# The keys of an attention layer stored head by head instead of token by token: contiguous evictions, and a stepped moving operand for the scores

## The chip, the cores and the metric

The kernel runs on one core of a Trainium2 chip. The metric is the device time of one execution in microseconds (us), as the median of several runs. Engines are called PE (TensorE matmul), PEld (TensorE weight load), DVE (VectorE), ACT (ScalarE), POOL (GpSimd) and SP (SyncE).

## The reference, cut to what matters

A patch embedding of 32 images of 36 tokens (1152 tokens, 192 features), one attention layer with 8 heads of 192 features each, and a mixture-of-experts layer, all in float32. The change touches the attention layer only:

```python
x2 = _layernorm(h)
q, k, v = split(x2 @ W_qkv + b_qkv)            # each reshaped to (b, 8, 36, 192)
energy = einsum('bhqd,bhkd->bhqk', q, k)
attn = softmax(energy, axis=-1) / sqrt(192)
out = einsum('bhal,bhlv->bhav', attn, v)
h = h + out.reshape(b, n, 8 * 192) @ W_proj + b_proj
```

Because (b, n, 1536) is reshaped straight to (b, 8, n, 192), a token's 1536 features are eight consecutive rows of 192, and a "head" of the reference is a run of 4.5 tokens. Nine tokens with 8 rows each make 72 rows, which are two such heads of 36 rows. The kernel computes a 72x72 block of scores for them, and masks the two quarters in which the heads would mix.

## The kernel before

The program has three stages: patch embedding with layer norm and v (until about 155 us of the span), attention (155 to 502 us), experts (from there on). The change lies in the second.

**Groups and the ring.** Attention works on four groups of G = 288 tokens. A group begins with 24 ring items: item i < 12 is a tile of q, item i >= 12 a tile of k. For each item PE makes five matmuls (line 87, called from 755) with a 128x128 stationary weight tile and 288 moving columns, into one of four PSUM banks, and an engine evicts the bank, with the bias added, into SBUF (`ring_item`, from line 800; the evictions' own lines are 814 for ACT, 914 for DVE). `OWNER` gives item i to ACT ("A") or DVE ("D"): items 0 to 7 all go to ACT, from item 8 on the two take turns, so that of the 12 items of k, ACT and DVE have six each and ACT has the last one. An item with i % 3 != 0 holds the first 128 features of one head and takes one eviction of 128x288 into `qm` or `km`; an item with i % 3 == 0 holds the remaining 64 features of two heads and takes two evictions of 64x288 into `qr` or `kr`. Before item i, PE waits until item i-4 has been evicted (`ring_free`).

The four arrays are laid out token by token, `[partition, G, HEADS]`: an eviction writes one head, so its 288 elements of 4 bytes lie 8 elements (32 bytes) apart. `qr` and `kr` have two more rows, which a DMA fills once with the mask (lines 678 and 679).

**Between ring and scores.** In groups 1 to 3, PE next transposes the previous group's tokens (lines 701, 704, two more ring items). Then it waits for the last evictions, and for the DMA that loads the group's v (`vp`, issued on SP's queue at line 670). SP issues that load behind the stores of the previous group's tokens, which wait for the previous group's layer norm on DVE.

**Scores and after.** A group has eight batches b of four blocks of 72x72. `scores(g, b)` makes, for each block, a float32 matmul of 128 features (line 713: stationary `qm`, 72 columns; moving `km`, 72 columns) and one of 64 features and the two mask rows (line 715: `qr`, `kr`). A float32 matmul is two LDWEIGHTS and two MATMUL instructions in the trace. So a batch has 16 MATMUL instructions, a group 128, the kernel 512. Both operands are contiguous runs of 72 elements, token by token with eight heads each.

DVE then takes maxima and subtracts, ACT takes exponentials, DVE sums and reciprocals (lines 924 to 938), POOL multiplies (876), PE transposes the probabilities (724), ACT copies them out (855), and `weigh` multiplies them with v (lines 735 and 736, 16 MATMUL instructions a batch), waiting until ACT has evicted the batch before (834 to 837). Scores run two batches ahead: PE's order is scores 0, 1, 2, transposes 0, scores 3, transposes 1, weigh 0, scores 4, transposes 2, weigh 1, and so on. From batch 6 on, parts of the output projection (line 87 from 746) come in between, and 60 matmuls of it close the group. Their stationary operand is one head of `oh`, `ol` or `os`, arrays that are laid out token by token as well: 96 columns that lie 8 elements apart.

Of the kernel before, what the change touches and what calls it, by code (L numbers as in the profile page):

```python
# [19 lines left out]
HEADS = 8  # L20
# [6 lines left out]
G = 288  # L27
# [5 lines left out]
DM, DR = 128, D - 128  # L33
# [4 lines left out]
NQK = 24  # L38
# [10 lines left out]
KB = DR + 2  # L49
# [3 lines left out]
def wait(eng, sem, value):  # L53

    if not isinstance(value, int) or value > 0:
        eng.wait_ge(sem, value)
# [100 lines left out]
def vit_moe_kernel(nc, xT, W1, b1, W2, b2, Wqp, bqk, Wv, bv, bp, blocks, gateT, Wgu, Wd, Wsgu, Wsd, out):  # L157
    with ExitStack() as ctx:
        def sb(name, shape, dt=F32):
            return ctx.enter_context(nc.sbuf_tensor(name, shape, dt))  # L160

        def sem(name):
            return ctx.enter_context(nc.semaphore(name))
# [60 lines left out]
        bqks = sb("bqks", [128, NQK])  # L224
# [6 lines left out]
        def load_raw(sp, c):  # L231
            cs = ds(c * WC, WC)
            wait(sp, s_spm, c)
            sp.dma_start(raw[0][:, 0:WC], Wqp[0:DM, cs]).then_inc(s_rawm, 16)
            wait(sp, s_spr, c)
            sp.dma_start(raw[1][0:DR, 0:WC], Wqp[DM:D, cs]).then_inc(s_rawr, 16)
            sp.dma_start(raw[1][DR:128, 0:WC], Wqp[DM:D, cs]).then_inc(s_rawr, 16)
# [351 lines left out]
        def items(g):  # L589

            return g * RING - 2 if not isinstance(g, int) or g > 0 else 0
# [19 lines left out]
        with ExitStack() as st:  # L611
# [5 lines left out]

            qm = sb("qm", [DM, G, HEADS])
            qr = sb("qr", [KB, G, HEADS])
            km = sb("km", [DM, G, HEADS])  # L620
            kr = sb("kr", [KB, G, HEADS])
            vp = sb("vp", [PAIR, VW + DR])
            ph = sb("ph", [DM, QKV], F32R)
            pl = sb("pl", [DM, QKV], F32R)
# [13 lines left out]
            s_blk = sem("s_blk")  # L638
# [24 lines left out]
            def bank(i):  # L663
                return B[RING_BANKS[i % 4]]

            @block.sync
            def _(sp):
                def load_v(g):
                    wait(sp, s_o, g * NB)
                    sp.dma_start(vp[:, 0:VW].rearrange("p (n d) -> p n d", d=D), v_dram[ds(g * G, G), :].rearrange(  # L670
                        "(n t) (j d) -> (t j) n d", t=9, j=HEADS)).then_inc(s_vin, 16)

                def store_x3(g):
                    sp.wait_ge(s_xtok, g * NT + NT)
                    for t in range(NT):
                        sp.dma_start(x3_dram[ds(g * G + t * T, T), :], xtok[:, t, :]).then_inc(s_x3out, 16)

                sp.dma_start(qr[DR:KB, :, :], blocks[0:2].rearrange("p (t j) -> p t j", j=HEADS)).then_inc(s_blk, 16)
                sp.dma_start(kr[DR:KB, :, :], blocks[2:4].rearrange("p (t j) -> p t j", j=HEADS)).then_inc(s_blk, 16)
                load_raw(sp, NQC)  # L680
                load_v(0)
                load_raw(sp, NQC + 1)
                with sp.Fori(0, NG - 1) as g:
                    store_x3(g)
                    load_v(g + 1)

            @block.tensor
            def _(pe):
# [18 lines left out]
                def scores(g, b):  # L707
                    if b >= NSB:
                        pe.wait_ge(s_sub, g * NB + b - NSB + 1)
                    for p in range(BP):  # L710
                        o = B[SCORE_BANKS[b % NSB]][0:PAIR, p * PAIR:(p + 1) * PAIR]
                        ts = slice((b * BP + p) * 9, (b * BP + p + 1) * 9)
                        pe.matmul(o, qm[:, ts, :].rearrange("p t j -> p (t j)"),  # L713
                                  km[:, ts, :].rearrange("p t j -> p (t j)"), start=True, stop=False)
                        ins = pe.matmul(o, qr[:, ts, :].rearrange("p t j -> p (t j)"),  # L715
                                        kr[:, ts, :].rearrange("p t j -> p (t j)"), start=False, stop=True)
                    ins.then_inc(s_e, 1)

                def turn_probs(g, b):
# [30 lines left out]
                def group(g):  # L750
# [12 lines left out]
                    for b in range(AHEAD):  # L763
                        scores(g, b)
                    for b in range(NB):
                        if b == 1 and not first:
                            pe.wait_ge(s_hsum, g)
                        if b + AHEAD < NB:
                            scores(g, b + AHEAD)
                        if b == 1 and not first:  # L770
                            pe.wait_ge(s_zero, 1)
                            logits(pe, B[1][:, 0:G], ds((g - 1) * G, G)).then_inc(s_rps, 1)
                        if b == NB - 2:
                            if first:
                                pe.wait_ge(s_spm, NQC + 2)
                                pe.wait_ge(s_spr, NQC + 2)
                            else:
                                pe.wait_ge(s_sc, g)
                            project(g, 0, 3, 0, HEADS // 2)
                        if b == NB - 1:  # L780
                            project(g, 0, 3, HEADS // 2, HEADS)
                        turn_probs(g, b)
                        if b >= 1:
                            weigh(g, b - 1)
# [15 lines left out]
            def ring_item(eng, g, i, evac):  # L800

                eng.wait_ge(s_qk, items(g) + i + 1)
                m, r = (qm, qr) if i < NQK // 2 else (km, kr)
                p, w = (i % 12) // 3, i % 3
                wait(eng, s_e, g * NB)
                if w > 0:
                    return evac(m[:, :, 2 * p + w - 1], bank(i)[:, 0:G], bqks[:, i:i + 1])
                evac(r[0:DR, :, 2 * p], bank(i)[0:DR, 0:G], bqks[0:DR, i:i + 1])
                return evac(r[0:DR, :, 2 * p + 1], bank(i)[DR:128, 0:G], bqks[DR:128, i:i + 1])

            @block.scalar
            def _(act):
# [26 lines left out]
                def group(g):  # L839
                    for i in range(NQK):  # L840
                        if OWNER[i] == "A":
                            ring_item(act, g, i, evac).then_inc(s_qka, 1)
                        if i == 3 and not isinstance(g, int):
                            root(g - 1)
                    if not isinstance(g, int):
                        x3_main(g - 1, NQK)
                    for b in range(AHEAD):
                        exps(g, b)
                    if isinstance(g, int):
                        high_parts(act, NQC, proj_parts, 0)  # L850
                    for b in range(NB):
                        act.wait_ge(s_at, g * NB + b + 1)
                        if not isinstance(g, int) or b >= 2:
                            act.wait_ge(s_o, g * NB + b - 1)
                        act.activation(pt[:, b % 2, :], B[4 + b % 2][0:PAIR, 0:BW], ACT.Copy,
                                       scale=float(D) ** -0.5).then_inc(s_atsb, 1)
                        if b + AHEAD < NB:
                            exps(g, b + AHEAD)
                        if b >= 1:
                            output(g, b - 1)  # L860
                        if b == 2 and isinstance(g, int):
                            high_parts(act, NQC + 1, proj_parts, 1)
                        if b == 1 and not isinstance(g, int):
                            act.wait_ge(s_rps, g)
                            act.activation(sel[:, ds((g - 1) * G, G)], B[1][0:E, 0:G], ACT.Sigmoid).then_inc(s_sc, 1)
                    output(g, NB - 1)
# [43 lines left out]
            def _(dve):  # L910
# [29 lines left out]
                def group(g, picks):  # L940
                    for i in range(NQK):
                        if OWNER[i] == "D":
                            ring_item(dve, g, i, evac).then_inc(s_qkd, 1)
                    if not isinstance(g, int) or g > 0:
                        x3_rest(g - 1, NQK)
                    for b in range(AHEAD):
                        centre(g, b)
                        sums(g, b)
                    for b in range(NB):
                        if b + AHEAD < NB:  # L950
                            centre(g, b + AHEAD)
                            sums(g, b + AHEAD)
                        if picks[b]:
                            dve.wait_ge(s_sc, 2)
                            first_picks.steps(picks[b])
# [526 lines left out]
```

## Time and profile before

| | us |
|---|---|
| median of 3 runs (782.23 to 787.82) | 785.66 |
| the profiled execution, its own time | 777.01 |
| its span, first to last instruction | 775.2 |
| PE busy in the span | 654.1 (84%) |
| PEld busy | 620.1 (80%) |
| DVE, ACT, POOL busy | 343.8, 258.5, 225.2 |

How to read it: the rows further down come from the one profiled execution, so sums are made against its 777.01 us. PEclk is the TensorE clock that was granted, 1.00 standing for 2.4 GHz and 0.50 for 1.2 GHz. A row "a/b/c" gives shortest, median and longest duration in ns. Matmuls overlap in the trace, so the distance between the starts of two matmuls, not the duration of one, is what a matmul costs PE.

### The profile page before, as it was taken

To read this page: it belongs to the slowest core of one execution; us is meant where nothing else is said; L and a number is where in the kernel's file an instruction comes from. 1 tells how busy PE (TensorE), PEld (TensorE's weight loads), DVE (VectorE), ACT (ScalarE), POOL (GpSimd) and SP (SyncE) were. 2 spreads that over 40 slices of the span, in tenths; PEclk is the share of its full clock that TensorE was granted. 3 is DMA by queue.
4 is the path that set the end of the run, shared out by engine and by line. 5 is a ranking of instruction groups with operands and counts; after the bars stand their busy time and mean duration, and the time that the engine had idled before them with its cause. 6 is when DMAs were issued, how large, how long until landed. Compare 5 with 4: busy or idle time off the path is not lost. (4 is left out here: it accounts for less than half of the span.)

```text
span 775.2 us, 12364 instructions
## 1 busy us (share of the span) xinstructions
PE 654.1 (84%) x4512; PEld 620.1 (80%) x4512; DVE 343.8 (44%) x781; ACT 258.5 (33%) x495; POOL 225.2 (29%) x284
## 2 busy tenths in 40 slices
PE   6999997688999789997999889979258988888893
PEld 6979785477998789987998789968148888888883
DVE  3242335325202540053823577079945446454551
ACT  4532130066325552185325552143011212212120
POOL 0241331004620043102420033234134454544533
PEclk9999999889558875799579965889769999998997
DMA  8532413361000500031000400090007667566641
GB/s 305 142 99 85 133 41 91 91 135 42 1 0 13 93 1 1 1 76 26 0 0 14 89 0 0 0 239 26 23 18 196 168 146 200 145 164 161 152 104 11
DMA packets 28902, 62.66 MB, mean 81 GB/s; under 512 B 4452, under 2 KB 18468, under 8 KB 28868
## 3 DMA queue, kind: packets, MB, share of 16 engines
q1 hardware_dynamic: 24264, 58.71, 28.4%
q0 software_dynamic: 4608, 3.55, 3.3%
q8 instruction: 18, 0.29, 0.2%
q14 instruction: 12, 0.10, 0.0%
HBM read 51.62 MB, written 10.62 MB: 80 GB/s over the span
## 5 line engine op out<-in xcount | busy, mean ns | idle before, releaser
L1168 PE MATMUL bank<-xgm,wgm 128*128 128x144 f32 x384 | 88.1, 314 | 1.8 <-issue 1.2
L1169 PE MATMUL bank<-xgr,wgr 128*128 128x144 f32 x384 | 85.5, 307 | 0.0
L876 POOL TENSOR_TENSOR pr<-pr,ri 72x288 f32<-72x288 f32 x32 | 21.2, 663 | 199.0 <-DVE ri L938 198.8
L735 PE MATMUL bank<-pt,vp 72*128 72x72 f32 x256 | 66.7, 354 | 8.1 <-ACT os L837 8.1
L1168 PEld LDWEIGHTS bank<-xgm,wgm 128*128 128x128 f32 x384 | 66.8, 211 | 3.0 <-issue 2.3
L1169 PEld LDWEIGHTS bank<-xgr,wgr 128*128 128x128 f32 x384 | 67.3, 211 | 0.0
L736 PE MATMUL bank<-pt,vp 72*128 72x72 f32 x256 | 66.2, 352 | 0.0
L735 PEld LDWEIGHTS bank<-pt,vp 72*128 72x128 f32 x256 | 55.6, 268 | 9.5 <-ACT os L837 7.2
L1256 ACT ACTIVATE sl<-bank 128x288 f32<-128x288 f32 x48 | 19.7, 411 | 123.8 <-PE bank L1169 123.8
L713 PE MATMUL bank<-km,qm 128*72 128x72 f32 x256 | 46.4, 280 | 12.1 <-DMA vp<-v_scratch 10.9
L736 PEld LDWEIGHTS bank<-pt,vp 72*128 72x128 f32 x256 | 55.3, 266 | 0.0
L1387 DVE TENSOR_TENSOR act<-bank,sl 128x288 f32<-128x288 f32 x48 | 22.0, 458 | 73.9 <-ACT sl L1256 73.8
L1332 POOL DMA_INDIRECT out<-ys,ids x32 | 48.8, 1523 | 13.7 <-issue 13.4
L418 PE MATMUL bank<-xh,w1h 128*128 128x288 f32 x144 | 44.4, 309 | 7.2 <-DVE w1l L535 7.2
L1185 PE MATMUL bank<-wdh,ah 128*72 128x192 f32 x192 | 49.9, 260 | 0.7 <-DVE al L1395 0.7
L600 DVE TENSOR_TENSOR xtok<-bank,bps 96x384 f32<-96x384 f32 x4 | 2.2, 553 | 105.9 <-PE bank L87 85.1
L1185 PE MATMUL bank<-wdl,ah 128*72 128x192 f32 x192 | 48.2, 251 | 0.0
L1185 PE MATMUL bank<-wdh,al 128*72 128x192 f32 x192 | 48.1, 251 | 0.0
L713 PEld LDWEIGHTS bank<-km,qm 128*72 128x72 f32 x256 | 36.7, 193 | 12.9 <-DMA vp<-v_scratch 11.5
L882 POOL TENSOR_TENSOR ol<-oraw,oh 128x288 fp32r<-128x288 f32 x32 | 25.4, 795 | 71.9 <-ACT oh L835 71.9
L715 PE MATMUL bank<-kr,qr 66*72 66x72 f32 x256 | 46.2, 279 | 0.0
L87 PE MATMUL bank<-x2h,wh 128*128 (+1 forms) x96 | 32.5, 339 | 13.2 <-DMA kr<-in_blocks 7.7
(200 smaller groups left out, 1842.4 us busy)
## 6 DMA issues: line engine op xcount, KB each, us to landing
wgm<-in_Wgu SPq DMA_DIRECT2D x16, 768.0 KB, 5.4
wd<-in_Wd SPq DMA_DIRECT2D x16, 576.0 KB, 7.8
v_scratch<-vtok SPq DMA_DIRECT2D x12, 576.0 KB, 3.6
vp<-v_scratch SPq DMA_DIRECT2D x4, 1728.0 KB
wgr<-in_Wgu SPq DMA_DIRECT2D x16, 384.0 KB, 7.0
xraw<-in_xT SPq DMA_DIRECT2D x3, 864.0 KB, 7.4
vtok<-in_W SPq DMA_DIRECT2D x6, 384.0 KB, 6.0
x3Tm<-in_Wqp SPq DMA_DIRECT2D x6, 384.0 KB, 3.3
```

The source lines that it names most:

```text
L87: ins = pe.matmul(out, a, b, start=(start and n == 0), stop=(stop and n == len(passes) - 1))
L418: ins = pe.matmul(B[m % 2][:, 0:G], w[:, m, k, :], x[:, k, :], start=(n == 0), stop=(n == len(parts) - 1))
L713: pe.matmul(o, qm[:, ts, :].rearrange("p t j -> p (t j)"), km[:, ts, :].rearrange("p t j -> p (t j)"), start=True, stop=False)
L715: ins = pe.matmul(o, qr[:, ts, :].rearrange("p t j -> p (t j)"), kr[:, ts, :].rearrange("p t j -> p (t j)"), start=False, stop=True)
L735: pe.matmul(B[6][:, cs], vp[:, v0:v0 + DM], pt[:, b % 2, cs], start=True, stop=True)
L736: ins = pe.matmul(B[7][:, cs], vp[:, v0 + DM:v0 + 2 * DM], pt[:, b % 2, cs], start=True, stop=True)
L882: pool.tensor_tensor(part(ol, b), oraw[:, 0, :], part(oh, b).bitcast(F32), ALU.subtract).then_inc(s_ol, 1)
L1168: pe.matmul(o, wgm[u][:, f:f + 128], xgm[u][:, :], start=True, stop=False)
L1169: ins = pe.matmul(o, wgr[u][:, f:f + 128], xgr[u][:, :], start=False, stop=True)
L1185: ins = pe.matmul(B[6 + u][0:HC, h * 256:h * 256 + D], a[:, k, h * HC:(h + 1) * HC], w[:, k, :], start=(n == 0), stop=(n == len(parts) - 1))
L1332: pool.indirect_dma_start(out_rows, bass.IndirectOffsetOnAxis(ap=ids[:, u, h:h + 1], axis=0), ys[u][:, h, :], None, compute_op=ALU.add).th ...
L1387: dve.tensor_tensor(act32[:, r, :, :], B[2 + r][:, 0:2 * CAP].rearrange("p (m c) -> p m c", m=2), sl[:, r, :, :], ALU.mult).then_inc(s_pro ...
```

## The change

`km` and `kr` become `[partition, HEADS, G]`. An eviction of k writes 288 adjacent elements. The moving operand of the scores has the same 72 elements in the same order as before (token by token, eight heads each), but each is now 288 elements (1152 bytes) from the one before it, and after eight heads the pattern returns to the next token. The two mask rows of `kr` are permuted on the host to fit. Everything on q, the stationary operands, the order of instructions and their number stay as they are.

```diff
-            km = sb("km", [DM, G, HEADS])
-            kr = sb("kr", [KB, G, HEADS])
+            km = sb("km", [DM, HEADS, G])
+            kr = sb("kr", [KB, HEADS, G])
...
-                sp.dma_start(kr[DR:KB, :, :], blocks[2:4].rearrange("p (t j) -> p t j", j=HEADS)).then_inc(s_blk, 16)
+                sp.dma_start(kr[DR:KB, :, :], blocks[2:4].rearrange("p (j t) -> p j t", j=HEADS)).then_inc(s_blk, 16)
...
-                                  km[:, ts, :].rearrange("p t j -> p (t j)"), start=True, stop=False)
+                                  km[:, :, ts].rearrange("p j t -> p t j"), start=True, stop=False)
...
-                                        kr[:, ts, :].rearrange("p t j -> p (t j)"), start=False, stop=True)
+                                        kr[:, :, ts].rearrange("p j t -> p t j"), start=False, stop=True)
...
-                m, r = (qm, qr) if i < NQK // 2 else (km, kr)
+                q = i < NQK // 2
...
+                def head(j, main):
+                    o = (qm if q else km) if main else (qr if q else kr)[0:DR]
+                    return o[:, :, j] if q else o[:, j, :]
...
-                    return evac(m[:, :, 2 * p + w - 1], bank(i)[:, 0:G], bqks[:, i:i + 1])
-                evac(r[0:DR, :, 2 * p], bank(i)[0:DR, 0:G], bqks[0:DR, i:i + 1])
-                return evac(r[0:DR, :, 2 * p + 1], bank(i)[DR:128, 0:G], bqks[DR:128, i:i + 1])
+                    return evac(head(2 * p + w - 1, True), bank(i)[:, 0:G], bqks[:, i:i + 1])
+                evac(head(2 * p, False), bank(i)[0:DR, 0:G], bqks[0:DR, i:i + 1])
+                return evac(head(2 * p + 1, False), bank(i)[DR:128, 0:G], bqks[DR:128, i:i + 1])
```

## Rows read from the trace of the kernel before

**Rows 1.** The page: busy tenths and granted clock in 40 slices of 19.4 us

```profile
PE   6999997688999789997999889979258988888893
PEclk9999999889558875799579965889769999998997
```

**Rows 2.** Evictions, 155 to 515 us: busy us, mean ns, idle before, releaser

```profile
L814 ACT ACTIVATE km<-bank,bqks 128x288 f32<-128x288 f32 x16 | 13.2, 826 | 2.6 <-PE bank L87 2.1
L834 ACT ACTIVATE oraw<-bank 128x288 f32<-128x288 f32 x32 | 13.0, 407 | 64.6 <-PE bank L736 60.0 <-POOL os L886 4.6
```

**Rows 3.** Timeline, end of group 0's ring: start us, duration us, engine, line

```profile
176.33 1.62 ACT L814 ACTIVATE kr<-bank,bqks 64x288 f32<-64x288 f32 x2 [0.47 <-PE bank L87]
...
176.66 0.29 PE L87 MATMUL bank<-x2s,wrl 128*128 128x288 f32 x1
...
177.32 0.29 PE L87 MATMUL bank<-x2s,wrl 128*128 128x288 f32 x1
177.98 0.78 ACT L814 ACTIVATE km<-bank,bqks 128x288 f32<-128x288 f32 x1
...
178.81 0.28 PE L713 MATMUL bank<-km,qm 128*72 128x72 f32 x1 [1.20 <-ACT km L814]
```

**Rows 4.** Timeline, end of group 1's ring, and SP's issue of its v load

```profile
251.50 0.36 SPq L670 DMA_DIRECT2D vp<-v_scratch  x1
...
260.95 0.78 ACT L814 ACTIVATE km<-bank,bqks 128x288 f32<-128x288 f32 x1
...
265.51 0.52 PE L713 MATMUL bank<-km,qm 128*72 128x72 f32 x2 [3.82 <-DMA vp<-v_scratch]
```

**Rows 5.** PE in group 2: a batch of scores between weigh batches, clock 1.00

```profile
361.07 0.39 PE L735 MATMUL bank<-pt,vp 72*128 72x72 f32 x2
...
362.85 0.29 PE L713 MATMUL bank<-km,qm 128*72 128x72 f32 x2
...
363.89 0.42 PE L724 MATMUL bank<-ident,pr 72*72 72x72 f32 x4
```

**Rows 6.** PE in group 2: the same at clock 0.50

```profile
371.89 0.45 PE L713 MATMUL bank<-km,qm 128*72 128x72 f32 x2
...
373.81 0.69 PE L724 MATMUL bank<-ident,pr 72*72 72x72 f32 x4
...
374.29 0.63 PE L735 MATMUL bank<-pt,vp 72*128 72x72 f32 x2
...
377.70 0.33 PE L713 MATMUL bank<-km,qm 128*72 128x72 f32 x1
```

**Rows 7.** Line 713, two of nine stretches: us, PE busy (count), PEld busy (count), clock, DMA share, GB/s

```profile
178.80:193.40 14.60, 6.43 (x48) 5.01 (x48) 1.00 0.21 56
265.00:275.30 10.30, 7.23 (x32) 5.72 (x32) 0.50 0.01 2
```

**Rows 8.** Weight loads of 96 columns, contiguous and with a step: ns

```profile
L87 PEld LDWEIGHTS bank<-wvh,x2gh x27: 159/160/276, 80.9 to 149.2; 128*96 128x96 f32 x27
L87 PEld LDWEIGHTS bank<-ph,oh x96: 258/279/285, 208.5 to 501.5; 128*96 128x96 f32 x96
```

**Rows 9.** Closing projection of groups 2 and 0 by stretches, columns PE, PEld, DVE, ACT, POOL, clock

```profile
402.90:413.80 10.90, 10.90 (x62) 10.90 (x62) 0.00 (x0) 1.29 (x4) 1.59 (x2) 1.00 0.00 0
229.30:240.10 10.80, 10.80 (x61) 10.80 (x62) 0.00 (x0) 1.29 (x4) 1.59 (x2) 0.77 0.01 2
```

**Rows 10.** PE idle among the batches of scores (timeline; three of ten)

```profile
183.01 0.45 PE L724 MATMUL bank<-ident,pr 72*72 72x72 f32 x4 [0.86 <-POOL pr L876]
...
369.55 0.44 PE L735 MATMUL bank<-pt,vp 72*128 72x72 f32 x2 [1.78 <-ACT os L837]
...
451.94 0.44 PE L735 MATMUL bank<-pt,vp 72*128 72x72 f32 x2 [2.48 <-ACT os L837]
```

**Rows 11.** Line 735 (weigh), first and last of four fast stretches, columns as in rows 7

```profile
178.80:193.40 14.60, 3.59 (x18) 2.75 (x19) 1.00 0.21 56
...
438.70:452.80 14.10, 2.35 (x12) 1.81 (x12) 0.88 0.00 0
```

More of the change, by code:

```diff
@@ L1453 @@
     blocks = _np.tile(blocks, (1, G * HEADS // PAIR))
+    blocks[2:4] = blocks[2:4].reshape(2, G, HEADS).transpose(0, 2, 1).reshape(2, G * HEADS)
     arrays = {
```

## The prediction

> **What bounds the kernel now.** I read the page first: busy tenths and the granted clock of PE. In the attention stage (slices 9 to 26) PE is at 6 to 9 tenths, and the clock swings between its two levels [rows 1]. So PE is the engine to follow, and it must be read at both levels. Next, the groups by line, for the evictions that the change shortens: an eviction of k takes 826 ns on ACT, and one of the same size that writes 288 adjacent elements takes 407 ns [rows 2]. The third view is the timeline at the ring's end, which tells whether anybody waits for those evictions. The fourth is the timeline of the score batches, with the waits among them, and a table by stretches to count the instructions at each clock.
>
> **Part 1, the evictions.** The 48 items of k's four rings issue 64 evictions (two for every third item), 32 on ACT and 32 on DVE. Each should fall by about 0.4 us. Nearly all of that saves nothing: in the k half of the ring PE is the one that is waited for. ACT sits idle for 0.47 us before its kr evictions because the bank is not computed yet [rows 3], and the groups by line name PE as the releaser of the km evictions [rows 2]. An item costs PE 177.32 - 176.66 = 0.66 us [rows 3]. Two engines that share the items have 1.3 us for each of theirs, and need 0.8 us for a km item and 1.6 for a kr item, 1.07 on average.
>
> What remains is the end of the ring, where PE waits for the last eviction.
>
> - Group 0: PE's last ring matmul ends at 177.61. ACT is still busy with kr until 177.95, starts km at 177.98 and ends it at 178.76; PE goes on at 178.81 after 1.20 us idle [rows 3]. With short evictions ACT is free when the bank is ready (0.33 us earlier) and the last one takes 0.40 instead of 0.78. Gain: 0.7 us.
> - Groups 1 to 3: ACT ends km at 261.73, but PE starts the scores at 265.51, 3.82 us idle, released by the DMA that loads vp [rows 4]. Groups 2 and 3 look the same, 3.71 and 3.40 us. That DMA was issued at 251.50, behind the stores of the tokens of the group before, while the ring was still at q. Nothing of k is ahead of it, so the gain turns into a longer wait for the same DMA: zero. The price of this edit if that cover were gone would be 0.7 us a group again.
>
> Part 1 gives -0.7 us. The mask rows are one DMA of the same size, long done: zero.
>
> **Part 2, the moving operand.** It is read by 512 MATMUL instructions of 72 columns. At full clock a batch of 16 takes 363.89 - 362.85 = 1.04 us, 65 ns each [rows 5]; at half clock 373.81 - 371.89 = 1.92 us, 120 ns each [rows 6]. That is 0.90 and 1.67 ns a column. It is set by the PE clock, so the memory keeps up with both. No row of the trace shows a moving operand with a step. The nearest rows are of the other operand: a weight load of 96 adjacent columns takes 160 ns at full clock, one of 96 columns that lie 8 elements apart 279 ns [rows 8]. And the closing projection, 60 matmuls with that stepped load, runs at one per (10.90 / 60) 181 ns at clock 1.00 and equally at a mean clock of 0.77 [rows 9]. Its 192 moving columns need half of that at full clock. So 181 / 96 = 1.89 ns for each stepped element is the pace of the read itself, whatever the clock.
>
> I bound the cost of a stepped moving element from both sides. Below: nothing, 65 and 120 ns an instruction stay, as a float32 column takes 0.90 ns at full clock and part of a slow read may hide in that. Below nothing can be excluded for the read itself. Above: each column is read twice, since a float32 instruction may run over its columns once for each half of the value, 2 x 136 = 272 ns. I take the price of the stepped load, 72 x 1.89 = 136 ns, because it is the same memory, the same engine and the same element size. A variant near it: the excess of the stepped load, (279 - 160) / 96 = 1.24 ns a column, added to 65 ns, gives 154 ns.
>
> Counting instructions by stretch and clock [rows 7]: line 713 has 48 in the first fast stretch, 16 in the fast part of group 1, 33 and 26 in the fast parts of the two stretches of mean clock 0.90 and 0.88, together 123 of 256. The other 133 run at half clock. Line 715 alternates with it: 246 fast and 266 slow instructions in all.
>
> Gross: 246 x (136 - 65) = 17.5 us, and 266 x (136 - 120) = 4.3 us, together 21.7 us.
>
> Part of it falls into waits that PE has today. Ten times in the score phase PE idles, for the first probabilities (0.86 and 0.51 us in group 0) or for ACT's evictions of the weigh batch before (0.30, 0.76, 0.68; 0.17, 1.78; 0.17, 1.78; 2.48 in groups 0 to 3) [rows 10]. ACT's evictions start when the weigh batch ends, so the scores that lie between can grow into the wait. A fast batch grows by 16 x 71 = 1.14 us, a slow one by 0.26, and the first wait has three batches ahead of it. Given back: 0.86 + 0.51 + 0.30 + 0.76 + 0.26, then 0.17 + 1.14 twice, and 1.14: 6.45 us. The rest is on the path, as PE passes the weigh batches, the projection and the next ring without pause, and v's next load is issued behind the layer norm that follows the projection, so it moves along.
>
> **Sum:** 21.7 - 6.45 - 0.7 = +14.6 us. The profiled execution took 777.01 us (span 775.2), so it would take 791.6. The median of the runs shown is 785.66, 8.65 above that execution; on it, 800.3 us. The likeliest case's own range goes from half the excess of an element (+4, 790) to 154 ns an instruction (gross 30.9, net +23.5), 809.
>
> **A rule weighed.** The trace has stores with a step of 32 bytes at twice the price of adjacent ones [rows 2] and a stepped load at 279 against 160 ns [rows 8]. The Trainium skill, "SBUF — State Buffer" (section "Door 1: The DMA port swizzle"), says that accesses stay at full rate only while they fall into the same 16-byte line. This speaks against the change: by it a step of 8 and one of 288 elements are alike, one line an element, and the sum stays as it is. "Vector Engine (DVE) Microarchitecture Reference" (section "5.2 Measured stream behaviour on trn2") of the Trainium skill has longer hops cheaper than short ones on VectorE, 1.73 against 2.50 ns a column. If that held on PE, an instruction would take 136 x 1.73 / 2.50 = 94 ns, an estimate from that page, and the kernel about 788 us. No row here has a long step.
>
> **Rivals.**
>
> - *The long step costs little.* The reader of the moving operand may fetch ahead, or pay less for a long hop. For it: at half clock 120 ns are nearly enough even for the price I take, and the stepped rows are all of short steps and of other ports. Against it: the stepped weight load is not hidden under its matmul. With nothing: 785.66 - 0.7 = 785.0. With half the excess, 100 ns an instruction: 246 x 35 = 8.6 us gross, slow ones nothing, each wait takes up to 0.56 a batch, 4.25 in all, so 8.6 - 4.25 - 0.7 = +3.7, 789.4. The VectorE figure above falls in here.
> - *Each column is fetched twice.* For it: a float32 matmul needs 0.90 ns a column and instruction where the float32r matmuls of the ring, five of 288 columns in 0.66 us [rows 3], need 0.46. Against it: the doubled time could as well be one fetch used twice. 512 x 272 = 139.3 us, less today's 246 x 65 + 266 x 120 = 47.9, is 91.4 gross; all 9.5 us of waits are used up; less 0.7: +81.2, 867 us.
> - *The clock falls earlier.* With 136 ns for 72 columns the array works less densely. The fast stretches with scores contain 18 + 22 + 22 + 12 = 74 weigh instructions of line 735 [rows 11], with line 736 148. A weigh batch takes 1.78 us at full clock (111 ns each) [rows 5] and 3.41 at half (213) [rows 6]. All of them slow: 148 x 102 ns = 15 us more, 815 us. Against it: the projection leaves the array as idle, and has the full clock throughout in group 2 [rows 9].
> - *The clock stays up, and the kernel gets faster.* In groups 1 to 3 the clock drops soon behind the longest waits (1.78, 1.78 and 2.48 us): in group 2 the wait ends at 369.55 and the scores at 371.89 run at half clock [rows 6, 10]. The longer scores fill most of these. Of the 512 weigh instructions some 270 run at half clock; all at full clock would save 27 us: 785.66 + 14.6 - 27 = 773 us. It decides from 145 weigh instructions on (nine batches of 17), and is over 1% from 220. Against it: group 0's clock fell after a wait of only 0.76, and the projections in between have dropped it without any wait.
>
> **How the numbers follow.** 136 to 154 ns or near it: 0.40, 800 us. Little or no cost: 0.33, 785 to 789.4. Twice: 0.11, 867. The clock falls: 0.09, 815. The clock stays up: 0.05, 773. The rest is spread over the likeliest case's own range. About 1% (7.9 us) is what a measurement of this kernel can tell from no change: faster 0.05; within it the cheap rival, 0.33; slower the rest, 0.62. The range runs from 783, under the no-cost case, to 822, over the falling clock; it leaves out the double fetch and the rising clock.
>
> **What the profile after would show.** Evictions of km and kr at about 0.40 us on ACT and a similar fall on DVE. In group 0 an idle time before line 713 of about 0.5 instead of 1.20 us. In groups 1 to 3 still 3.4 to 3.8 us of waiting for vp, with the eviction done earlier. A batch of scores at 2.2 us at either clock (0.9 to 1.2 us at full clock would show the step to be cheap, 4.3 us the double fetch). Waits of line 735 for ACT's eviction shorter by about 1.1 us where they were 1.78 or more. Weigh batches still at 1.8 or 3.4 us. The prediction is wrong if the full-clock batch stays at 1.04 us, or if the count of weigh batches at half clock moves by more than four.

## The result, and the profile after the change

The kernel after the change takes 799.59 us (median of 20 runs, 785.37 to 809.43), the one before 783.33 us (20 runs, 773.09 to 792.13). The ratio is 1.0157, with a 95% interval of 1.011 to 1.0203: slower by 1.1 to 2.0%. This ratio, like every ratio with an interval below, compares fast runs only, those within 1.5% of each kernel's fastest (8 of the 20 after, 11 of the 20 before); the medians of all runs stand at 1.021. The profiled executions lie 23.7 us apart (800.73 and 777.01 us), the medians 16.3, so amounts read from the two profiles are likely too large for the median run.

**The evictions.** The groups by line, 155 to 524 us (busy us, mean ns, idle before, releaser), answer to [rows 2]:

```profile
L919 DVE TENSOR_SCALAR km<-bank,bqks 128x288 f32<-128x288 f32 x16 | 8.3, 518 | 8.7 <-PE bank L87 8.7
L819 ACT ACTIVATE km<-bank,bqks 128x288 f32<-128x288 f32 x16 | 8.0, 501 | 7.5 <-PE bank L87 7.5
```

The line of DVE in the kernel before, 155 to 515 us:

```profile
L914 DVE TENSOR_SCALAR km<-bank,bqks 128x288 f32<-128x288 f32 x16 | 12.6, 787 | 2.4 <-PE bank L87 2.1
```

An eviction of k fell from 826 to 501 ns on ACT, not to the 407 of the plain copy, and from 787 to 518 ns on DVE. What it gained became idle time: ACT's wait for PE ahead of km grew from 2.1 to 7.5 us.

The timeline at the end of the ring of group 0, against [rows 3], and of group 1, against [rows 4]:

```profile
179.55 0.29 PE L87 MATMUL bank<-x2s,wrl 128*128 128x288 f32 x1
179.89 0.50 ACT L819 ACTIVATE km<-bank,bqks 128x288 f32<-128x288 f32 x1 [0.31 <-PE bank L87]
...
180.44 0.45 PE L713 MATMUL bank<-km,qm 128*72 128x72 f32 x2 [0.59 <-ACT km L819]
...
266.49 0.50 ACT L819 ACTIVATE km<-bank,bqks 128x288 f32<-128x288 f32 x1 [0.33 <-PE bank L87]
...
272.06 0.52 PE L713 MATMUL bank<-km,qm 128*72 128x72 f32 x2 [5.12 <-DMA vp<-v_scratch]
```

In group 0 PE idles 0.59 instead of 1.20 us: that is the whole use of the shorter evictions. In group 1 the last one ends at 266.99, and PE still waits until 272.06 for the load of vp.

**The scores.** The timeline of PE in group 2, against [rows 5] and [rows 6]: a batch that begins at full clock (which falls at 380.5), a weigh batch, and a batch at half clock.

```profile
377.34 0.39 PE L735 MATMUL bank<-pt,vp 72*128 72x72 f32 x2
...
379.13 0.41 PE L713 MATMUL bank<-km,qm 128*72 128x72 f32 x2
...
381.14 0.66 PE L724 MATMUL bank<-ident,pr 72*72 72x72 f32 x4
381.59 0.63 PE L735 MATMUL bank<-pt,vp 72*128 72x72 f32 x2
...
385.00 0.45 PE L713 MATMUL bank<-km,qm 128*72 128x72 f32 x2
...
387.01 0.42 PE L724 MATMUL bank<-ident,pr 72*72 72x72 f32 x2
```

Both batches take 2.01 us, 126 ns an instruction or 1.75 ns a column. They took 1.04 and 1.92. The first three batches of group 0, all at full clock, have the same pace of 126 ns. The rows also show what else has changed: line 735 follows the transposes (381.14, 381.59) without any of the waits of [rows 10], and the weigh batch behind 381.59 takes 3.41 us, because the clock has fallen. It fell 3.4 us after it had risen, as the table by stretches says (us, then PE, PEld, DVE, ACT, POOL busy with their counts, then the clock):

```profile
155.60:524.00 368.40, 344.15 (x2129) 338.44 (x2130) 125.09 (x311) 147.63 (x306) 78.95 (x100) 0.68 0.13 27
366.90:377.10 10.20, 10.20 (x72) 9.47 (x71) 5.31 (x14) 1.74 (x4) 1.99 (x3) 0.50 0.00 0
377.10:380.50 3.40, 3.40 (x32) 3.40 (x31) 0.62 (x2) 1.83 (x6) 0.96 (x2) 1.00 0.00 0
380.50:414.60 34.10, 34.10 (x201) 34.10 (x199) 22.96 (x51) 13.48 (x34) 11.88 (x16) 0.50 0.00 0
```

The attention stage runs at a mean clock of 0.68, where the kernel before has 0.76:

```profile
155.60:502.90 347.30, 315.92 (x2142) 308.12 (x2142) 133.45 (x311) 156.53 (x306) 78.61 (x100) 0.76 0.14 27
```

In group 2 the full clock had lasted from 357.2 to 370.8 us; now it lasts from 377.1 to 380.5.

**Where the time went.** I summed the distances between the starts of successive matmuls, by kind, over the attention stage of the two profiles:

| | before, us | after, us | difference |
|---|---|---|---|
| scores (512 instructions) | 48.4 | 64.7 | +16.3 |
| weigh (512) | 84.6 | 97.7 | +13.1 |
| transposes of the probabilities (128) | 12.8 | 14.1 | +1.3 |
| waits of PE among these batches, with the end of the instruction ahead of each | 10.7 | 0 | -10.7 |
| wait for k's last eviction, group 0 | 1.2 | 0.6 | -0.6 |
| projection (480) | 88.2 | 88.0 | -0.2 |
| weigh instructions that start at half clock | 274 | 410 | |

These come to +19.2 us. Of the other 4.5 us between the two executions, 2.4 are longer waits for vp; the rest lies outside the batches and the projection. The lists of waits of PE (us in total, times, longest), after the change and then before it:

```profile
PE bank L713 <- DMA vp<-v_scratch: 13.3, 3, 5.1
...
PE bank L713 <- ACT km L819: 0.6, 1, 0.6
```

```profile
PE bank L713 <- DMA vp<-v_scratch: 10.9, 3, 3.8
PE bank L735 <- ACT os L837: 8.1, 8, 2.5
...
PE bank L724 <- POOL pr L876: 1.4, 2, 0.9
PE bank L713 <- ACT km L814: 1.2, 1, 1.2
```

The wait for vp has grown from 10.9 to 13.3 us, and the entries for probabilities and for ACT's evictions of the weigh batches, together 9.5 us of idle time before, are no longer there.

### The profile page after: what moved, and what is told of

Read it like the earlier page. It is cut to its first block and busy times, and to the rows that moved or that the text cites. A ratio compares the mean times of both kernels' runs of the same rounds, so it can differ in the third digit from the quotient of the medians.

```text
span 798.9 us, 12364 instructions
## 1 busy us (share of the span) xinstructions
PE 689.5 (86%) x4512; PEld 656.0 (82%) x4512; DVE 335.5 (42%) x781; ACT 249.8 (31%) x495; POOL 225.8 (28%) x284
## 5 line engine op out<-in xcount | busy, mean ns | idle before, releaser
L735 PE MATMUL bank<-pt,vp 72*128 72x72 f32 x256 | 74.8, 392 | 0.0
L736 PE MATMUL bank<-pt,vp 72*128 72x72 f32 x256 | 74.5, 390 | 0.0
L713 PE MATMUL bank<-km,qm 128*72 128x72 f32 x256 | 55.3, 306 | 13.9 <-DMA vp<-v_scratch 13.3
L735 PEld LDWEIGHTS bank<-pt,vp 72*128 72x128 f32 x256 | 64.0, 306 | 0.0
L736 PEld LDWEIGHTS bank<-pt,vp 72*128 72x128 f32 x256 | 63.5, 304 | 0.0
L715 PE MATMUL bank<-kr,qr 66*72 66x72 f32 x256 | 55.0, 304 | 0.0
L713 PEld LDWEIGHTS bank<-km,qm 128*72 128x72 f32 x256 | 42.6, 211 | 14.6 <-DMA vp<-v_scratch 13.8
L1337 POOL DMA_INDIRECT out<-ys,ids x32 | 48.4, 1512 | 13.7 <-issue 13.4
L418 PE MATMUL bank<-xh,w1l 128*128 128x288 f32 x144 | 43.4, 302 | 0.0
```

Source lines behind the costliest of these rows:

```text
L418: ins = pe.matmul(B[m % 2][:, 0:G], w[:, m, k, :], x[:, k, :], start=(n == 0), stop=(n == len(parts) - 1))
L713: pe.matmul(o, qm[:, ts, :].rearrange("p t j -> p (t j)"), km[:, :, ts].rearrange("p j t -> p t j"), start=True, stop=False)
L735: pe.matmul(B[6][:, cs], vp[:, v0:v0 + DM], pt[:, b % 2, cs], start=True, stop=True)
L736: ins = pe.matmul(B[7][:, cs], vp[:, v0 + DM:v0 + 2 * DM], pt[:, b % 2, cs], start=True, stop=True)
L1337: pool.indirect_dma_start(out_rows, bass.IndirectOffsetOnAxis(ap=ids[:, u, h:h + 1], axis=0), ys[u][:, h, :], None, compute_op=ALU.add).th ...
```

## The experiments

The theory after the result had two parts. A: the moving operand's step costs a fixed time per element, and nothing else in the change costs anything. B: the scores, spread thin over longer instructions, take the clock down, and the weigh batches pay for that. The rival to A is that the layout or the evictions cost time themselves. The rival to B is that longer scores or the missing waits bring the clock down, thin or not. Ratios are to the kernel before, run on the same chip. The clock of a whole execution is known for every run: in the 51 of the kernel before beside these experiments it was 0.829 to 0.849 in the mean, in the 20 of the changed kernel 0.794 to 0.832.

**1. The evictions alone.** From the changed kernel; scores read 72 adjacent elements, so q meets other keys.

```diff
-km[:, :, ts].rearrange("p j t -> p t j")
+km[:, :, :].rearrange("p j t -> p (j t)")[:, fs]   # fs: 72 elements of the block; kr likewise
```

> k is stored head by head (contiguous evictions), but the scores read 72 adjacent elements of it as the moving operand, so each score pairs q with other keys; that part of the result is left out. Theory (the step of the moving operand is the whole cost): a batch of scores back at 1.04 us at full clock and 1.92 at half, the ten waits of PE among the batches back, half-clock weigh instructions back near 274 of 512, and the time equal to the kernel before less 0.3 to 0.7 us (ratio 0.995 to 1.003). Rival (the new layout of k or the shorter evictions cost something themselves, through the clock or through the eviction's writes): ratio above 1.005.

Ratio 0.9961, 0.9919 to 1.0003. A batch of scores is at 66 ns an instruction again (120 at half clock), and seven of PE's ten waits for ACT's evictions and for probabilities are back, with 7.1 us:

```profile
PE bank L714 <- DMA vp<-v_scratch: 13.3, 3, 5.0
PE bank L736 <- ACT os L843: 5.7, 5, 1.8
...
PE bank L725 <- POOL pr L882: 1.4, 2, 0.9
PE bank L714 <- ACT km L820: 0.6, 1, 0.6
```

The list shows the long wait for vp here too, so it does not need the step. But it came to 12.3 and 13.1 us in experiments 2 and 4 as well, which keep the old evictions, so its growth from 10.9 us cannot be put down to the shorter ones. 317 weigh instructions started at half clock, between 274 and 410, nearer to the kernel before. In time the layout and its evictions cost nothing that can be measured, and their gain is at the edge of it.

**2. A short step.** From the kernel before; only the order of reading changes.

```diff
-km[:, ts, :].rearrange("p t j -> p (t j)")
+km[:, ts, :].rearrange("p t j -> p j t")            # step 8 elements; kr likewise
```

> The layout and the evictions of the kernel before; only the order in which the moving operand's 72 elements are read differs: head by head, so that consecutive elements are 8 elements (32 bytes) apart; the columns of the scores are permuted against values and mask, which is the part of the computation that changes. Theory (one slow read per element, whatever the length of the step): about 126 ns an instruction as after the change, or up to 136 ns as the stepped weight load has it; ratio 1.015 to 1.025. Rival (only the long step of 1152 bytes is slow): 65 ns at full clock, ratio 1.00. Second rival (short steps are dearer than long ones, as the evictions' 2.4 ns an element suggest): 150 ns or more an instruction, ratio above 1.03.

Line 713 in this kernel (shortest/median/longest ns, first and last start):

```profile
L713 PE MATMUL bank<-km,qm x256: 296/312/397, 178.8 to 493.6; 128*72 128x72 f32 x128
```

The shortest is 296 ns where the kernel before has 226; between starts it is 132 ns at both clocks, 1.84 ns a column, where the long step has 126. Ratio 1.0312 (1.0246 to 1.0378), 406 weigh instructions at half clock. So a step of 32 bytes is as slow as one of 1152, and a little slower. The first rival (only the long step is slow) is out. The second (short steps are dearer) expected 150 ns and a ratio above 1.03: the pace speaks against it, the ratio is as it said, and above the 1.015 to 1.025 of the theory. 6 ns more for each of 512 instructions are 3 us; what else separates this kernel from the changed one stays open.

**3. Runs of nine.** From the changed kernel; all is computed.

```diff
-km[:, :, ts].rearrange("p j t -> p t j")
+km[:, :, ts]                                        # eight runs of 9; kr likewise
...
-dve.tensor_tensor(pr[:, b % 4, :, :], sc, mx..., ALU.subtract)
+for p in range(BP):
+    ins = dve.tensor_scalar(pr[:, b % 4, p, :].rearrange("q (t j) -> q j t", j=HEADS),
+        sc[:, p, :].rearrange("q (j t) -> q j t", j=HEADS), mx[:, b % 4, p:p + 1], None, ALU.subtract)
```

> k head by head, the moving operand read as eight runs of nine adjacent elements, so the key columns come in the order (head, token); DVE writes the centred scores back in the old order (four small instructions instead of one a batch), so everything is computed. Theory (a read is slow only where each element starts anew): 65 to 85 ns an instruction at full clock, weigh clocks as before, ratio 0.997 to 1.006. Rival (any pattern with more than one run is slow): 126 ns and ratio 1.015 or more. DVE's four small instructions take 0.6 to 0.9 us instead of 0.45 and lengthen the first wait of a group by as much.

65 ns an instruction at full clock and 120 at half: for the read itself, jumping every nine elements is free. The ratio, 1.011 (1.0053 to 1.0167), missed the expectation. What the reordering on DVE cost is in the groups by line of this kernel:

```profile
L934 DVE TENSOR_SCALAR pr<-bank,mx 72x72 f32<-72x72 f32 x128 | 30.2, 337 | 1.1
L831 ACT ACTIVATE pr<-pr 72x288 f32<-72x288 f32 x32 | 14.2, 443 | 54.6 <-DVE pr L934 54.5
```

Four instructions of 337 ns are 1.35 us a batch where one of 453 ns did it. ACT waited 54.5 us for them (38.2 us before), and PE's waits for probabilities rose from 1.4 to 3.0 us. All waits among the batches came to 10.8 us, 1.3 more than before, so they are the smaller part of some 9 us. The larger is the clock: its mean was 0.72, and 357 weigh instructions started at half clock where 274 did, at 102 ns more each [rows 5, 6] 8.5 us. The columns of the scores were as dense here as before, so thin columns are not the only thing that lowers the clock; whether the longer waits did it stays open.

**4. Dense columns for the same time.** The kernel before with each score matmul issued twice into the same sum, so scores come out doubled.

```diff
+for n in range(2):
     pe.matmul(o, qm..., km..., start=(n == 0), stop=False)
+pe.matmul(o, qr..., kr..., start=False, stop=False)
 ins = pe.matmul(o, qr..., kr..., start=False, stop=True)
```

> The kernel before with every matmul of the scores issued twice into the same sums (scores come out doubled): as much time on PE at full clock as the stepped read (130 against 126 ns per instruction of before), but with moving columns in every cycle. It tells why the clock falls. Theory (the array runs thinner, and the granted clock follows that): the clock stays up through the fast stretches, half-clock weigh instructions at or below the 274 of before, PE's waits gone; at full clock a batch takes 2.1 us. Rival (longer scores or vanished waits alone bring the clock down): half-clock weigh instructions near 400, and as a batch then takes 3.85 us at half clock, a ratio of 1.05 or more.

```profile
155.00:505.00 350.00, 322.66 (x2635) 315.47 (x2636) 134.63 (x311) 156.44 (x306) 78.44 (x100) 0.84 0.14 27
```

With 512 more instructions the kernel did not get slower: the ratio is 0.9862 (0.9782 to 0.9943), but that rests on two runs, and the median of all twelve is 783.98 us against 781.52. The row (whole attention stage, columns as in the table by stretches above) has a mean clock of 0.84 where before it was 0.76, and in each of the twelve executions the clock was above any of the kernel before (0.867 to 0.903); 124 weigh instructions started at half clock instead of 274. A batch takes 2.1 us at full clock (32 instructions of 65 ns), as long as the stepped one, yet the clock rises. The length of the scores does not bring it down. Nor do missing waits: they fell from 9.5 to 2.6 us here, and experiment 6 takes them to zero with the clock up.

```profile
PE bank L738 <- ACT os L840: 2.6, 4, 1.4
```

**5. The same with exact results.** Each pair is issued twice, the second overwriting the first.

```diff
+for n in range(2):
     pe.matmul(o, qm..., km..., start=True, stop=False)
     ins = pe.matmul(o, qr..., kr..., start=False, stop=True)
```

> The kernel before with each pair of score matmuls issued twice, the second pair overwriting the first, so the result is exact. Repeats the doubled run without changing the data. Theory (dense columns hold the clock up): half-clock weigh instructions 100 to 200 of 512, ratio 0.98 to 1.00 in spite of 512 more instructions. Rival (the doubled run was a lucky state, or its other data mattered): half-clock weigh instructions near 274 and a ratio of 1.03 or more.

Ratio 0.9939 (0.9894 to 0.9984), from five runs; the median of all twelve is 788.53 us against 784.23. So the time is about unchanged, in spite of 512 more instructions. 67 weigh instructions started at half clock, and PE's waits came to 2.6 us again. The table by stretches of this kernel, whole attention stage:

```profile
155.00:504.00 349.00, 317.51 (x2655) 310.68 (x2656) 138.58 (x327) 158.53 (x310) 82.38 (x105) 0.87 0.15 31
```

Mean clock 0.87, against 0.76; over the whole execution 0.865 to 0.895 in all twelve.

**6. Dense filler ahead of the stepped reads.** The changed kernel, with a contiguous pair ahead of each stepped pair and overwritten by it.

```diff
+pe.matmul(o, qm..., km[:, :, :].rearrange("p j t -> p (j t)")[:, fs], start=True, stop=False)
+pe.matmul(o, qr..., kr[:, :, :].rearrange("p j t -> p (j t)")[:, fs], start=False, stop=True)
 pe.matmul(o, qm..., km[:, :, ts].rearrange("p j t -> p t j"), start=True, stop=False)
 ins = pe.matmul(o, qr..., kr[:, :, ts].rearrange("p j t -> p t j"), start=False, stop=True)
```

> The changed kernel, with a contiguous pair of score matmuls ahead of each stepped pair, overwritten by it (exact result). A batch gets 16 x 65 = 1.04 us (full clock) or 1.92 us (half) longer. Theory (the clock part of the change's price comes from thin columns): half-clock weigh instructions fall from 410 to 150 to 300 of 512, which pays back 11 to 26 us of the 33 to 50 us that the filler costs, ratio to the kernel before 1.02 to 1.04. Rival (the stepped instructions hold the clock down by themselves): half-clock weigh instructions stay near 410, a batch takes 3.95 us, ratio 1.06.

```profile
155.00:520.00 365.00, 341.04 (x2645) 335.90 (x2646) 125.70 (x311) 147.51 (x306) 78.80 (x100) 0.87 0.13 26
```

The table's row has a mean clock of 0.87, where the changed kernel has 0.68, and only 83 weigh instructions at half clock instead of 410. Median of six runs 803.39 us against 784.23 of the kernel before, 1.024, where the medians of the changed kernel stand at 1.021. The scores grew from 64.7 to 102.1 us, the weigh batches fell from 97.7 to 64.8: the filler nearly paid for itself. So the stepped reads do not hold the clock down by themselves: with dense columns between them the same reads leave it up.

**7 and 8. What makes a read slow.** The kernel before, with the moving operand read at a step of 2 and of 4 elements.

```diff
-km[:, ts, :].rearrange("p t j -> p (t j)")
+km[:, ts, :].rearrange("p t (h w) -> p w (t h)", w=2)   # then w=4; kr likewise
```

> Layout and evictions of the kernel before; the moving operand is read in two passes of 36 elements that lie 2 elements (8 bytes) apart: heads 0, 2, 4, 6 of each token, then 1, 3, 5, 7. Scores' columns are permuted against values and mask; that part of the computation changes. One look for the pace of the 512 instructions. Theory (a read pays for each element that is not adjacent to the one before): 120 ns or more at full clock. Rival (the price is one per line of 16 bytes, so two elements of a line share it): 65 ns at full clock, 120 at half.

> As the run with a step of 2 elements, now with a step of 4 (16 bytes): four passes of 18 elements over heads 0 and 4, then 1 and 5, and so on; the scores' columns are permuted against values and mask. Theory after the step-2 run (the price is one per line of 16 bytes): 120 to 136 ns an instruction at full clock. Rival (only steps over 16 bytes cost): 65 ns.

Line 713 with a step of 2, and then with a step of 4 (shortest/median/longest ns, first and last start):

```profile
L713 PE MATMUL bank<-km,qm x256: 225/322/396, 182.3 to 471.8; 128*72 128x72 f32 x128
```

```profile
L713 PE MATMUL bank<-km,qm x256: 295/311/394, 178.9 to 495.4; 128*72 128x72 f32 x128
```

The shortest duration is the one at full clock: 225 ns at a step of 2, as in the kernel before (226), and 295 at a step of 4. Between starts it is 67 and 132 ns. The theory as first put (each element that is not adjacent pays) missed for step 2, and its rival, one price per 16-byte line, held in both. (A step of 3, which would tell elements that share a line from hops under 16 bytes, was not tried.) The two took 781.63 and 814.46 us, a single run each.

**9. The stepped weight load taken out of the projection.** This comes from the number on which the prediction rested: if a stepped load makes the projection 181 ns a matmul, the attention output should be stored head by head, not k. All is computed.

```diff
-oh = sb("oh", [DM, G, HEADS], F32R)                 # ol, os_, oraw likewise
+oh = sb("oh", [DM, HEADS, G], F32R)
...
-(oh[:, ts, j], ol[:, ts, j], os_[:, ts, j])
+(oh[:, j, ts], ol[:, j, ts], os_[:, j, ts])
...
-act.activation(part(oh, b), B[6][:, 0:BW], ACT.Copy)
+act.activation(part(oh, b), B[6][:, 0:BW].rearrange("p (t j) -> p j t", j=HEADS), ACT.Copy)
```

> q and k as in the kernel before; the attention output (oh, ol, os and its copy oraw) is stored head by head instead, so that the 480 projection matmuls load 96 adjacent columns, and ACT reads the bank with a step of 8 elements and writes runs of 36. All is computed. Theory (the stepped weight load sets the projection's 181 ns and thins it): 90 to 120 ns a matmul at full clock, 165 to 190 at half, more of it at full clock; 20 to 40 us less, ratio 0.95 to 0.98. ACT's four evictions a batch may take up to 0.5 instead of 0.4 us each. Rival (ACT's stepped read of the bank costs as much as its stepped write, 0.8 us): 1.6 us more on ACT behind each weigh batch, PE's waits for it grow from 8 to 20 us and more, ratio 0.99 or above.

746.20 us, ratio 0.9507, 0.9469 to 0.9545. First the projection's loads, then, among the groups by line, ACT's evictions, and the timeline of the projection at full clock:

```profile
L87 PEld LDWEIGHTS bank<-ph,oh x92: 159/163/281, 213.5 to 469.7; 128*96 128x96 f32 x92
```

```profile
L837 ACT ACTIVATE oraw<-bank 128x288 f32<-128x288 f32 x32 | 13.0, 407 | 54.5 <-PE bank L736 51.5 <-POOL os L889 3.0
L838 ACT ACTIVATE oh<-bank 128x288 fp32r<-128x288 f32 x32 | 12.9, 404 | 0.0
```

```profile
458.62 0.25 PE L87 MATMUL bank<-ph,oh 128*96 128x192 f32 x1
458.71 0.25 PE L87 MATMUL bank<-ph,ol 128*96 128x192 f32 x1
458.80 0.25 PE L87 MATMUL bank<-pl,oh 128*96 128x192 f32 x1
458.89 0.25 PE L87 MATMUL bank<-phh,os 128*96 128x192 f32 x1
458.98 0.25 PE L87 MATMUL bank<-prl,os 128*96 128x192 f32 x1
```

The load of 96 columns takes 163 ns where it took 279 [rows 8], a matmul 90 ns at full clock and 160 at half where it took 181 [rows 9]. The projection fell from 88.2 to about 58 us, 2.5 of them waits. ACT reads the bank with a step of 8 elements and writes runs of 36 in 407 ns, the same as before [rows 2].

**10. Both.** Experiment 9 with each score pair issued twice, as in 5.

> The attention output head by head as in the run before, and each pair of score matmuls issued twice (exact result). Theory (dense columns hold the clock up, but with the faster projection there is less to gain): half-clock weigh instructions at or below 120 of 512 instead of 240, 33 us more of scores at full clock against 12 us of waits and 15 to 20 us of clock: ratio to the kernel before 0.945 to 0.96, no clear gain over the run without filler. Rival (the two gains add): ratio below 0.943.

734.11 us, ratio 0.9331 (0.9279 to 0.9384). I had expected no clear gain over experiment 9, and the rival held: the slowest of six runs, 737.42 us, is below the fastest of the five of experiment 9, 745.16 us. (They ran on two chips, on which the kernel before took 784.0 and 784.23 us.)

```profile
155.00:460.00 305.00, 270.02 (x2654) 262.78 (x2654) 138.17 (x323) 157.79 (x308) 82.21 (x104) 0.92 0.17 35
```

The clock is at 0.92 in the mean, and 17 weigh instructions are left at half clock.

## Why the prediction held, and where it did not

The forecast was 800.3 us on a median of 785.66, a ratio of 1.019; measured were 799.59 us and 1.0157. The total is near, and not because every term was. On the two profiles the sum was to be +14.6 us and came to +19.2: the step cost 5.4 us less than forecast, the waits gave back some 4 more, and a loss of 14.4 us through the clock, which I had put among the rivals, was not in the sum. That these nearly cancel is luck. By a sign that the prediction itself named, a count of half-clock weigh batches that moves by more than four, it was wrong: the count moved by 136 instructions, more than eight batches.

- **Evictions save next to nothing (-0.7 us).** Held. The idle time in group 0 fell by 0.6 us, groups 1 to 3 still wait for vp, and the evictions alone give 0.9961 with an interval that reaches 1. The size of one was off: 501 ns, not 0.40 us, as the 407 ns had been measured on a copy without the bias.
- **136 ns a stepped instruction.** The mechanism held: a read whose pace does not follow the clock. The size was 126 ns, and the term came out at 16.3 instead of 21.7 us. The rivals "the long step costs little" and "each column is fetched twice" fell with it. The rule of the 16-byte line in the Trainium skill ("SBUF — State Buffer", section "Door 1: The DMA port swizzle") agrees with the traces: two elements of a line cost nothing extra (67 ns), one a line costs 126 to 132 ns. Long hops cheaper than short ones, as the Trainium skill has it for VectorE ("Vector Engine (DVE) Microarchitecture Reference", section "5.2 Measured stream behaviour on trn2"), holds here only as 126 against 132 ns, not as 94 against 136.
- **Give-back 6.45 us.** For an unchanged clock it was near: in experiments 4 and 5, whose batches of scores are as long and whose clock is up, 2.6 of the 9.5 us stay, so 6.9 went. After the change all of it went (10.7 us in the table). In groups 1 to 3 the batches with the longest waits had run at full clock, and nearly all of them now run at half; that the slower weigh batches took the last 2.6 us is the likely reading, not a tried one.
- **The clock.** This is the step that failed. I gave "the clock falls earlier" 0.09 and 15 us as a case apart; it happened together with the likeliest case: +13.1 us of weigh and +1.3 of transposes, from 136 weigh instructions against the 148 of that rival. My argument against it was that the projection leaves the array as idle and kept the full clock in group 2. One such stretch was no proof that another thin one would do no harm. Experiments 4, 5, 6 and 10 show the opposite sign of the same thing: with denser columns it rose. Experiment 3 shows that it can fall without thin ones.
- **The rival on the other side** (the clock stays up as the waits fill) was wrong in this kernel: the waits did fill and the clock fell. But its price was real. Dense filler brought what stepped scores could not.

How much of the change's price is the clock can only be estimated: by the table 14.4 of 19.2 us are slower weigh batches and transposes, and 2.6 us of waits went with them, so 14.4 - 2.6 = some 12 us, over half. This is for an execution of 800.73 us with a clock of 0.80; the 20 executions run from 785.37 us at 0.832 to 809.43 us at 0.794, so the share differs among them.

## What to carry to other kernels

Before a layout is changed for an eviction, ask who waits for the eviction, and which operand of TensorE pays for the step; store so that the matmul's operands have at least two elements a 16-byte line, and let ScalarE read PSUM with the step, which cost nothing here. A matmul that runs thin costs its own time and, as far as these runs show, through the granted clock that of its neighbours: price both, by the rows at either clock. The stepped weight load that gave the prediction its number was itself worth 5%: a row that prices somebody else's edit may be the better edit.

## What the runs showed that I had not expected

- Issuing every score matmul twice costs the kernel about nothing (0.9939 by the ratio, 788.53 against 784.23 us by the medians, with exact results), and on top of the better layout it makes it faster: 0.9331 against 0.9507.
- A read with a step of 8 bytes, or in runs of nine elements, is as fast as a contiguous one (67 and 65 ns for 72 float32 columns at full clock).
- ScalarE's eviction with a bias takes 501 ns for 128x288 where the copy takes 407, both contiguous.
